# A five-layer graph network on one core: aggregation with the adjacency as the moved operand, 448 columns at a time

## The diff under test

The product is formed in the other order. A layer first aggregates x itself and multiplies by W1 afterwards. `xs` holds the high and low part of x in f16 and gives the weights of PE; `adj` is moved, 448 columns at a time (7 groups of 7 half blocks of 64 columns). The sums come out turned (features on partitions), so that no transposes are needed in front of W1: DVE multiplies by the inverse degree and adds 0.1 x0 turned (`x0T`, loaded by DMA for each group), ACT and DVE split into high and low parts, and PE makes the 3 to 5 result blocks that are complete, 6 matmuls each, within the next group. Degrees are summed in the first layer: DVE adds up a group's blocks of `adj` in f16, PE sums that over partitions with a matrix of ones, and the inverse is stored in DRAM and loaded for the later layers. The stage between the networks makes no product any more: DVE does the whole normalisation, ACT and DVE split x, and PE turns x0 within the first group. The layers are written out without hardware loops. In the code `NG` is 7, `GH` 7, `GW` 448, `NB` 25, `KC` 2, `XR` 5.

```diff
-    adj, adj_end = place("adj", (P, NB, NB, P), F16)
+    adj, adj_end = place("adj", (P, 2 * NB, NB, HALF), F16)
...
-    z, z_end = place("z", (P, 2 * NB, ZW), F16)
+    xs, _ = place("xs", (P, 2, NB, 2, D), F16)
...
+    x0T_dram = nc.dram_tensor("x0T_scratch", [P, KC, NB * P], F32).ap()
+    inv_dram = nc.dram_tensor("inv_scratch", [NG, GW], F32).ap()
...
+            for b in range(NB):
+                store_x0T(b)
...
+            for layer in range(LAYERS):
+                for g in range(NG):
+                    if layer + g > 0:
+                        sp.wait_ge(mean_lo, 2 * (layer * NG + g))
+                    sp.dma_start(x0T[:], x0T_dram[:, :, g * GW:(g + 1) * GW]).then_inc(x0T_loaded, 16)
...
+                        sp.dma_start(inv[:], inv_dram[g:g + 1, :].broadcast_to([P, GW])).then_inc(inv_loaded, 16)
...
-            for g in range(NB // G):
-                pool.wait_ge(rstd_made, g + 1)
-                for i in range(g * G, (g + 1) * G):
-                    nc.gpsimd.tensor_scalar(h[:, i, :], h[:, i, :], mean_var[:, i, 0:1], rstd[:, i:i + 1],
-                                            ALU.subtract, ALU.mult).then_inc(x1_ready, 1)
...
ACT
+            for n in range(NB // G):
+                deviation(n + 1, G)
+                act.wait_ge(x1_ready, n + 1)
+                for b in range(n * G, (n + 1) * G):
+                    nc.scalar.activation(xs[:, 0, b, 0, :], h[:, b, :], ACT.Copy).then_inc(x_hi, 1)
+
+            act.wait_ge(w1_split, 1)
+            for b in range(NB):
+                act.wait_ge(x0_turned, b + 1)
+                if b >= XR:
+                    act.wait_ge(x0_stored[b % XR], 16 * (b // XR))
+                nc.scalar.activation(x0T_ring[:, b % XR], ps[:, X0B[b % 2], 0:D].rearrange("p (k c) -> p k c", k=KC),
+                                     ACT.Copy, scale=ALPHA).then_inc(x0_copied, 1)
...
+            for layer in range(LAYERS):
+                for g in range(NG):
...
+                    for k in range(KC):
+                        act.wait_ge(meant, 2 * n + k + 1)
+                        nc.scalar.activation(hT[:, k, 0, at_:at_ + GW], x0T[:, k, :], ACT.Copy).then_inc(mean_hi, 1)
+                    if layer < LAYERS - 1:
+                        for b, _ in group_blocks(g):
+                            act.wait_ge(out_done, layer * NB + b + 1)
+                            nc.scalar.activation(xs[:, (layer + 1) % 2, b, 0, :], ps[:, ZL + b % NZL, 0:D],
+                                                 ACT.Relu).then_inc(x_hi, 1)
+                    else:
+                        deviation(NB // G + g + 1, len(group_blocks(g)))
...
DVE
+            def sum_blocks(g):
+                part = adj[:, g * GH:(g + 1) * GH]
+                link(nc.vector.tensor_tensor(out=halves_sum[:], in0=part[:, :, 0:2, :], in1=part[:, :, 2:4, :], op=ALU.add))
+                for b in range(4, NB - 1, 2):
+                    last = nc.vector.tensor_tensor(out=halves_sum[:], in0=halves_sum[:], in1=part[:, :, b:b + 2, :], op=ALU.add)
+                    if b < NB - 3:
+                        link(last)
+                last.then_inc(blocks_summed, 1)
+
+            def mean_factors(g):
+                dve.wait_ge(deg_summed, g + 1)
+                if g > 0:
+                    dve.wait_ge(inv_stored, 16 * g)
+                link(nc.vector.tensor_scalar(inv[:], ps[:, DEGB, 0:GW], 1.0, 1 / (1 - ALPHA), ALU.max, ALU.mult))
+                nc.vector.reciprocal(inv[:], inv[:]).then_inc(inv_made, 1)
...
+            for n in range(NB // G):
+                layernorm(range(n * G, (n + 1) * G), n + 1).then_inc(x1_ready, 1)
+                if n > 0:
+                    x1_lo(n - 1)
...
+            x1_lo(NB // G - 1)
+
+            for layer in range(LAYERS):
+                for g in range(NG):
+                    n = layer * NG + g
+                    at_ = g % 2 * GW
+                    if layer == 0:
+                        sum_blocks(g)
+                        mean_factors(g)
+                        dve.wait_ge(inv_made, g + 1)
+                    else:
+                        dve.wait_ge(inv_loaded, 16 * (n - NG + 1))
+                    dve.wait_ge(x0T_loaded, 16 * (n + 1))
+                    for k in range(KC):
+                        dve.wait_ge(agg_done, 2 * n + k + 1)
+                        if k > 0:
+                            dve.wait_ge(meant, 2 * n + k)
+                        link(nc.vector.tensor_tensor(out=mean[:], in0=ps[:, AGG + n % 2 * 2 + k, 0:GW], in1=inv[:],
+                                                     op=ALU.mult))
+                        nc.vector.tensor_tensor(out=x0T[:, k, :], in0=x0T[:, k, :], in1=mean[:],
+                                                op=ALU.add).then_inc(meant, 1)
...
+                    for k in range(KC):
+                        dve.wait_ge(mean_hi, 2 * n + k + 1)
+                        nc.vector.tensor_tensor(out=hT[:, k, 1, at_:at_ + GW], in0=x0T[:, k, :],
+                                                in1=hT[:, k, 0, at_:at_ + GW], op=ALU.subtract).then_inc(mean_lo, 1)
+                    blocks = [b for b, _ in group_blocks(g)]
+                    if layer < LAYERS - 1:
+                        for b in blocks:
+                            dve.wait_ge(x_hi, (layer + 1) * NB + b + 1)
+                            nc.vector.scalar_tensor_tensor(
+                                out=xs[:, (layer + 1) % 2, b, 1, :], in0=ps[:, ZL + b % NZL, 0:D], scalar=0.0,
+                                in1=xs[:, (layer + 1) % 2, b, 0, :], op0=ALU.max, op1=ALU.subtract).then_inc(x_lo, 1)
...
PE
+            def sum_degrees(g):
+                pe.wait_ge(blocks_summed, g + 1)
+                if g > 0:
+                    pe.wait_ge(inv_made, g)
+                for n, part in enumerate((halves_sum[:, :, 0, :], halves_sum[:, :, 1, :], adj[:, g * GH:(g + 1) * GH, NB - 1, :])):
+                    last = nc.tensor.matmul(ps[:, DEGB, 0:GW], ones16_layers[:], part, start=(n == 0), stop=(n == 2))
+                last.then_inc(deg_summed, 1)
+
+            def make_blocks(layer, g):
+                for b, at_ in group_blocks(g):
...
+                    for k in range(KC):
+                        for a, c in ((0, 0), (0, 1), (1, 0)):
+                            last = nc.tensor.matmul(ps[:, ZL + b % NZL, 0:D], hT[:, k, a, at_:at_ + P], w1s[:, k, c, :],
+                                                    start=(n == 0), stop=(n == 3 * KC - 1))
...
+            for layer in range(LAYERS):
+                for g in range(NG):
+                    n = layer * NG + g
+                    if n >= 2:
+                        pe.wait_ge(meant, 2 * (n - 1))
+                    for b in range(NB):
+                        if layer == 0 and b == (4 if g == 1 else 20) and g > 0:
+                            sum_degrees(0 if g == 1 else g)
+                        if layer == 0 and g == 1 and b == 20:
+                            sum_degrees(1)
+                        if b == (14 if n == 1 else 8) and n > 0:
+                            pe.wait_ge(mean_lo, 2 * n)
+                            if n == 1:
+                                pe.wait_ge(x0_copied, NB)
+                            make_blocks(*divmod(n - 1, NG))
+                        if layer == 0 and g == 0:
+                            pe.wait_ge(x_lo, b + 1)
+                        elif g == 0:
+                            pe.wait_ge(x_lo, layer * NB + (b + 1 if b > group_blocks(NG - 2)[-1][0] else 1))
+                        for k in range(KC):
+                            for c in range(2):
+                                last = nc.tensor.matmul(ps[:, AGG + n % 2 * 2 + k, 0:GW], xs[:, layer % 2, b, c, k * P:(k + 1) * P],
+                                                        adj[:, g * GH:(g + 1) * GH, b, :],
+                                                        start=(b == 0 and c == 0), stop=(b == NB - 1 and c == 1),
+                                                        skip_group_check=True)
...
+                        if n == 0:
+                            if b >= 2:
+                                pe.wait_ge(x0_copied, b - 1)
+                            for k in range(KC):
+                                last = nc.tensor.transpose(ps[:, X0B[b % 2], k * P:(k + 1) * P],
+                                                           h[:, b, k * P:(k + 1) * P], identf[:])
+                            last.then_inc(x0_turned, 1)
+            pe.wait_ge(mean_lo, 2 * NG * LAYERS)
+            make_blocks(LAYERS - 1, NG - 1)
```

More of the change, by code:

```diff
@@ L144, in gnn_resnorm_kernel @@
     shared = at[0]
+    GH = 7
+    GW = GH * HALF
+    NG = -(-N // GW)
+    assert NG * GH <= 2 * NB and NG % 2 == 1 and 2 * GW % P == 0
     outT, outT_end = place("outT", (P, 2, 2, KC, P), F16, shared)
@@ L154, in gnn_resnorm_kernel @@
     assert o <= nc.sbuf_usable_end
[L156 to L161, removed]
+    hT, o = place("hT", (P, KC, 2, 2 * GW), F16, shared)
+    XR = 5
```

(158 more changed lines are left out.)

135 lines of the change are left out of this document (59 added, 76 removed).

## The computation

```python
N, D, E = 3125, 256, 50000           # nodes, features, edges (src, dst, weight)

# first network: weighted sum over edges, then a linear layer; residual and norm
h = segment_sum(edge_weight[:, None] * x[dst], src, N)
x = layernorm(x + h @ W0.T + b0)

# second network: five layers of mean aggregation mixed with x0
def gcn_layer(x0, x, W):
    agg = segment_sum(x[src], dst, N)
    deg = segment_sum(ones(E), dst, N)
    agg = agg / maximum(deg, 1.0)[:, None]
    return (0.1 * x0 + 0.9 * agg) @ W

x0 = x
out = relu(gcn_layer(x0, x0, W1))
for _ in range(4):
    out = relu(gcn_layer(x0, out, W1))
x = layernorm(x + out)
```

## The kernel as it stood

| | before |
|---|---|
| time, median of 3 | 1711.31 us (1709.54 to 1711.5) |
| profiled execution | 1712.25 us, span 1710.5 us |
| PE busy | 1529.5 us (89%) |
| PE weight loads busy | 1178.4 us (69%) |
| DVE busy | 922.1 us (54%) |
| ACT busy | 802.2 us (47%) |
| POOL busy | 200.8 us (12%) |
| PE's share of the chain of waits | 77% |
| the chain's share of the layers' matmuls (line 979) | 41% |
| mean granted TensorE clock | 0.978 |

### Profiler output for the unedited kernel

One profiled execution on the slowest core, in us unless ns is written; L12 is line 12 of the kernel. 1 busy time (PEld: TensorE's weight loads), 2 busy tenths in 40 slices (PEclk: granted clock), 3 DMA queues, 4 the chain that ended last, 5 costly groups with the idle time before them and its releaser, 6 DMA issues.

```text
span 1710.5 us, 47401 instructions
## 1 busy us (share of the span) xinstructions
PE 1529.5 (89%) x12609; PEld 1178.4 (69%) x12610; DVE 922.1 (54%) x3136; ACT 802.2 (47%) x2168; POOL 200.8 (12%) x736
## 2 busy tenths in 40 slices
PE   0677999999989888997768999999999999999996
PEld 0422566666656666665447888888888888888886
DVE  2666789898888888886662222222222222222434
ACT  0367889898888888986642111111111111111000
POOL 1422222222111111110060000000000000000000
PEclk9999999999999999999879999999999999999999
DMA  3000000000000000000022000000000000002002
GB/s 98 1 1 1 1 2 1 2 2 2 1 2 2 2 2 2 2 1 2 6 113 70 18 21 21 20 21 18 21 21 18 21 18 21 21 15 102 25 25 78
DMA packets 29945, 35.25 MB, mean 21 GB/s; under 512 B 2648, under 2 KB 28741, under 8 KB 29672
## 3 DMA queue, kind: packets, MB, share of 16 engines
q1 hardware_dynamic: 29800, 33.88, 6.0%
HBM read 24.12 MB, written 9.75 MB: 20 GB/s over the span
## 4 chain that ended last, share of the span: by engine, by line
PE 77%; DVE 8%; issue 7%; ACT 4%; DMA 1%; DVEq 1%; ACTq 1%; SPq 1%; POOLq 1%; POOL 0%
PE ps L979 41%; PE ps L914 10%; PE ps L407 6%; PE ps L891 5%; PE ps L888 5%; PE ps L894 5%; PE ps L904 4%; PE ps L396 2%; DVE lo_rows L703 1%; DVE h L717 1%; ACT lo_rows L469 1%; DVE key_rows L705 1%; DMA wgt_raw<-in_edge_weight 1%; ACT wadj L481 1%; DVE lo_rows L709 1%
## 5 line engine op out<-in xcount | busy, mean ns | idle before, releaser
L979 PE MATMUL ps<-z,adj 128*128 128x256 f16 x6250 | 731.1, 273 | 3.3 <-DVE z L807 2.0
L979 PEld LDWEIGHTS ps<-z,adj 128*128 (+1 forms) x6250 | 609.6, 98 | 89.8 <-issue 4.7
L888 PE MATMUL ps<-key_rows,lo_rows 128*128 128x400 f16 x666 | 228.0, 342 | 48.0 <-DVE key_rows L705 45.1
L469 ACT ACTIVATE lo_rows<-lo_rows,scal 128x128 f16<-128x128 f16 x666 | 238.8, 400 | 44.1 <-DVE lo_rows L703 43.7
L914 PE MATMUL ps<-y,wadjT 128*128 (+1 forms) x1875 | 240.9, 275 | 8.8 <-ACT wadjT L493 7.2
L891 PE MATMUL ps<-key_rows,lo_rows 128*128 128x400 f16 x666 | 228.2, 343 | 5.7 <-ACT lo_rows L469 4.5
L894 PE MATMUL ps<-key_rows,lo_rows 128*128 128x400 f16 x666 | 228.0, 342 | 1.1
L914 PEld LDWEIGHTS ps<-y,wadjT 128*128 128x128 f16 x1875 | 179.1, 99 | 60.8 <-ACT wadjT L493 14.7
L370 POOL TENSOR_TENSOR scal<-tab,win_key 128x4 f32 (+1 forms) x666 | 146.4, 222 | 600.7 <-ACT lo_rows L469 342.1
L717 DVE TENSOR_TENSOR h<-ps,h 128x512 f32<-128x512 f32 (+1 forms) x325 | 203.8, 662 | 15.8 <-PE ps L914 15.4
L705 DVE TENSOR_SCALAR key_rows<-iota_key,scal 128x400 f16<-128x400 f16 x666 | 211.5, 318 | 0.0
(11 more groups left out here) (115 smaller groups left out, 1047.6 us busy)
## 6 DMA issues: line engine op xcount, KB each, us to landing
base_ring<-base_scratch SPq DMA_DIRECT2D x125, 128.0 KB, 2.0
x_scratch<-h SPq DMA_DIRECT2D x5, 640.0 KB, 2.9
base_scratch<-base_ring SPq DMA_DIRECT2D x25, 128.0 KB, 1.7
h<-x_scratch SPq DMA_DIRECT2D x1, 3200.0 KB, 10.6
h<-in_x SPq DMA_DIRECT2D x1, 3072.0 KB
result<-h SPq DMA_DIRECT2D x4, 640.0 KB
result<-h SPq DMA_DIRECT2D x1, 512.0 KB
w<-in_L_gnn_W SPq DMA_DIRECT2D x1, 256.0 KB, 10.5
```

The costliest lines, as they stand in the source:

```text
L469: nc.scalar.activation(rows[:, q, 1, :], rows[:, q, 0, :], ACT.Copy, scale=scal[:, s, q, 2:3]).then_inc(wh_made[s][q], 1)
L888: nc.tensor.matmul(ps[:, CNT + side, 0:NB * WIN], lo_rows[s][:, q, 0, :], keys, start=first, stop=True, skip_group_check=True)
L979: last = nc.tensor.matmul(ps[:, AGG + j, 0:width], adj[:, it * G + j, b, :], z[:, (1 - parity) * NB + b, half * D:half * D + width], start ...
```

## Timing with the edit

The edit saved 2.9% of the run time.

The changed kernel took 1662.24 us (median of 4, 1659.16 to 1663.35) against 1711.4 us for the kernel before (median of 4). The ratio is 0.9712 with a 95% interval of 0.9695 to 0.9729: 2.9% faster.

The account below looks back on a forecast made before the run. The prediction took PE's columns to bound the layers: PE start at 888 us, 3 for the lowered clock, 752 of PE work, 5 of waiting and a 13 us tail sum to 1661 us, range 1642 to 1688.

Parts of the forecast that it names:

- That PE's columns bound the layers: Layers: PE works without a pause and columns count; 752 us of PE after the change where 788 stood.
- The price of a matmul, 107 ns at 256 columns and in proportion 187.6 at 448: Layers' aggregation: 107 ns for 256 columns, scaled to 187.6 ns for 448; 3500 matmuls take 657 us.
- PE starts near 888 us, held by ACT's copies behind the split: Stage between networks: the first group waits for ACT's copies of turned x0, made after all 25 high parts; start near 888 us.
- DVE's sums in the first layer, 0.62 us a pass if f16 runs at twice the f32 rate, 5 us of waiting: First layer: 11 passes a group, 7 us, fit under PE's 21 except in the second group; 5 us of waiting.
- The other rate, 1.1 us and 20 us of waiting: First layer: at full price, 1.1 us a pass, each group waits 3 to 4 us, 20 in all.
- A tail of 13 us: End of the kernel: the tail behind PE's columns stays near the 13 us of the kernel before.
- PE sum: All PE work from the layers' start: aggregation 657 us, products by W1 80, transposes 11, degrees 4; 752 us.
- The strongest way to the other side, a cost of moving adj in pieces: Aggregation: 64-column pieces cost over 14 ns a matmul; at 20 ns, 70 us more, 1731 us; slower overall had chance 0.05.

## Afterwards

### Why the prediction was right, and where it was not

**The outcome.** The kernel was predicted at 1661 us and took 1662.2. The main cause is that PE, which hardly pauses in the layers in either kernel, has less to do there. Aggregation went from 6250 matmuls of 111.4 ns (696 us) to 3500 of 189.2 ns (662 us), and the transposes in front of W1 from 22 us to 5.5. Putting 96 of the 100 transpose pairs back into the changed kernel made it 22.0 us slower, 1684.2 us, so PE time counts in full. Beside that, the stage between the networks, 58.3 us before, is 34.2 us. Before, the chain of waits spends 22 us of it on PE's transposes and products; after, nothing. These 24 us, half as much as the whole change gained, are read from the two traces alone, as no run takes the products out by themselves. Given back are 13 us of products by W1 within the layers, 4 of degree sums, 4 of waits and 7.5 at the end.

**That PE's columns bound the layers:** right. The chain of waits shows them joined almost without gaps: PE waits 1.3 us within the layers before and some 4 after. The 34 us of aggregation fall into three parts. 35,125 fewer columns (3136 rows of the product are moved for instead of 3200, and there is no column of ones) are 15 us. 2750 fewer matmuls at the fixed 2.5 ns are 7 us. The last 12 us are that the old ones took 4.5 ns over their columns instead of 2.5. These go with where the rows of `z`, the operand that was moved, start. A row is 1028 bytes long, so only every fourth starts at a multiple of 16 bytes; in the trace of the kernel before the matmuls of these rows stood 108.9 ns apart on the mean, those of the others 112.3, and the cheap places moved by one block from layer to layer as the aligned rows do. The column of ones itself is a small part: with it left out of the kernel before, matmuls took 110.6 ns instead of 111.4 and the kernel 3 us less.

**The price of a matmul, 107 ns at 256 columns and in proportion 187.6 at 448:** wrong, though the sum hardly shows it. The step took a pair of transposes at 0.43 us, a piece of the chain at 913 us, and took it away from a block measured at 920 to 927 us, where a pair took 0.22 us. The 0.43 belongs to the lower clock just after the start of the layers: the 20 matmuls in front of it took 182 ns each, those in mid layer 111. With 0.22 the price is 111.4 ns before, and the changed kernel shows 189.2 and 109.2 ns: 6 us more for 3500 and 1.6 for 750 than the prediction had. The transposes cost 5.5 us at that price instead of 11, which takes most of that back. Scaling by the ratio of columns was also wrong in form, since part of the price doesn't grow with them: with 320 and 256 moved columns it was 135.8 and 109.2 ns, always 2.5 ns over the columns. The Trainium skill, "TensorE: Matmul & The Clock Gate", section "Wait — 56ns, not 53.3ns?", puts the spacing of back-to-back matmuls on a warm array at N / 2.4 GHz plus about 2.5 ns; the traces of the turned kernels agree at all three widths, and the aggregation of the kernel before, at 4.5 ns, doesn't.

**PE starts near 888 us, held by ACT's copies behind the split:** right in mechanism; 885.0 us was measured, since DVE's step per five blocks was 7.0 us and not 7.5. The trace shows one wait of 18.0 us for such a copy. But the hold was worth less than the prediction's picture suggests: with the copies let in after every five blocks, PE worked from 860.7 us on, in pieces between waits for DVE, and the kernel gained only 5.9 us (1656.4 us). DVE then waited 11.1 us for ACT's square roots, which stood behind the copies, and a step took 10.3 us.

**DVE's sums in the first layer, 0.62 us a pass if f16 runs at twice the f32 rate, 5 us of waiting:** right. The pass of 896 columns took 625 ns, and PE waited 3.5 us for the sums and 0.3 us for the split ahead of them, both in the second group, some 4 in all. The other rate, 1.1 us and 20 us of waiting, did not occur. The Trainium skill, "VectorE: DVE Perf Modes", section "The perf-mode tier table", has a `tensor_tensor` on bf16 data in SBUF at twice the rate of fp32. The trace agrees with that for f16: in the same kernel 448 columns of f32 cost 625 ns too.

**A tail of 13 us:** mis-sized. From the end of the aggregation to the end of the span are 20.5 us. The prediction had the last 2.6 us of products in its PE sum, so it allowed about 16. The rest is the 4.1 us of mean and split that PE waits for, partly forgotten, and the clock that it loses by waiting: the last 24 products took 5.32 us at a granted clock of 0.50, where 24 took 2.62 us at 1.00.

**The strongest way to the other side, a cost of moving adj in pieces:** it wasn't there. With the same number of columns moved as one contiguous run the kernel took 1662.4 us and a matmul still 189.2 ns.

So the total came out within 2 us by terms that are off by 1 to 6 us in both directions. That the point is so close is partly luck; the range held because what bounds the layers was right.

### What to carry to other kernels

When PE has no gaps, count what it has to do per layer, and ask what the order of a product forces on it. Turning the product dropped the two transposes of every result block and half a block of padding, and that, with cheaper aggregation matmuls and a shorter stage between, gave the gain; moving 448 columns instead of 320 gave 5 us of 49. Look where the rows of a moved operand start: the odd column that `z` carried for the degree put three rows in four off a multiple of 16 bytes, and by the traces some 12 us of the gain come from its absence. Take a price from a place of full clock, and from the same place as the total that it is taken out of. Before releasing an engine from one wait, look who stands behind it in the same queue: of 18 us that PE waited for ACT, the release gave 6.

### What the runs showed of the hardware

- A matmul moved from seven pieces of 64 f16 columns, 3200 bytes apart, and one moved from a contiguous run took the same 189.2 ns for 448 columns.
- In the kernel before, alternating moves of 256 and 257 columns took 111.4 ns on the mean, and 110.6 ns with 256 throughout; 256 columns in the turned kernels took 109.2 ns.
- In the kernel before, matmuls whose moved row starts at a multiple of 16 bytes stood 108.9 ns apart on the mean; with rows that start 4, 8 or 12 bytes behind one it was 112.3 ns.
- DVE's reciprocal of 128 x 448 f32 took 2.95 us, while a multiplication or addition of that size took 0.62 us; at one column it took 164 ns. Between the two sizes that is 6.2 ns a column.
- After 4.1 us of near idleness PE's next 24 matmuls ran at a granted clock of 0.50, 222 ns instead of 109 each. In the kernel with the early copies of turned x0 the same 24, after the same pause, took 4.45 us instead of 5.32.
